# A Winograd down product moved behind the last attention mix, and the last output quarters stored in another order

**Profiler page.** How to read it: one execution, slowest core, us unless ns; L and a number is a source line. 1 busy time by engine, 2 the same in 40 slices (tenths; PEclk the granted TensorE clock), 3 DMA queues, 4 the chain that set the end, 5 groups by cost and what they waited for, 6 DMA issues and landing times.

```text
span 198.2 us, 3493 instructions
## 1 busy us (share of the span) xinstructions
PE 191.0 (96%) x1279; PEld 118.0 (60%) x1279; DVE 144.8 (73%) x339; ACT 104.9 (53%) x176; POOL 102.6 (52%) x97
## 2 busy tenths in 40 slices
PE   7999999999999999999999999999999999999990
PEld 2459675874444445864488446854584488644870
DVE  1687989888993368859997669689895596236952
ACT  4589866669912253969740044969531431076400
POOL 1399987672799931552267523522537621023581
PEclk9999999999999999999999999999999999999998
DMA  6999995295509305568900613749100056600006
GB/s 216 328 424 282 224 386 105 57 266 109 106 0 315 112 0 106 103 220 134 278 13 3 212 38 68 141 182 192 19 5 0 0 106 109 212 0 0 3 0 212
DMA packets 38001, 26.19 MB, mean 132 GB/s; under 512 B 32225, under 2 KB 35297, under 8 KB 36705
## 3 DMA queue, kind: packets, MB, share of 16 engines
q1 hardware_dynamic: 37984, 25.98, 47.7%
HBM read 13.91 MB, written 4.19 MB: 91 GB/s over the span
## 4 chain that ended last, share of the span: by engine, by line
PE 80%; DVE 8%; DMA 4%; ACT 3%; POOL 1%; issue 1%; SPq 1%; DVEq 0%; ACTq 0%
PE big L346 18%; PE big L347 18%; PE big L348 18%; PE big L572 5%; PE big L571 5%; PE big L570 5%; DMA ctx_sb<-in_ctxT 2%; PE big L500 2%; PE big L504 2%; PE big L501 2%; DVE y_hl L1019 2%; PE big L404 1%; DMA wqkb<-in_WqkbT 1%; DVE wup_lo L1025 1%; DVE row_max L943 1%; PE big L352 1%
## 5 line engine op out<-in xcount | busy, mean ns | idle before, releaser
L762 ACT ACTIVATE x<-x,neg_mean 128x512 f32<-128x512 f32 x16 | 11.5, 720 | 35.9 <-DVE neg_mean L1014 35.9
L348 PE MATMUL big<-attnT,xT_lo 128*128 128x512 f16 (+2 forms) x84 | 26.0, 321 | 0.0
L347 PE MATMUL big<-attnT,xT_hi 128*128 128x512 f16 (+2 forms) x84 | 26.0, 321 | 0.0
L346 PE MATMUL big<-attnT,xT_hi 128*128 128x512 f16 (+2 forms) x84 | 25.9, 321 | 0.0
L1287 POOL TENSOR_TENSOR rstd<-var,minus_half 128x1 f32<-128x1 f32 x16 | 12.1, 762 | 24.8 <-DVE neg_mean L1014 24.8
L348 PE MATMUL big<-yT,wup_lo 128*128 128x512 f16 x60 | 22.7, 379 | 0.0
L347 PE MATMUL big<-yT,wup_hi 128*128 128x512 f16 x60 | 22.7, 379 | 0.0
L346 PE MATMUL big<-yT,wup_hi 128*128 128x512 f16 x60 | 22.7, 379 | 0.0
L1275 POOL TENSOR_TENSOR xT_lo<-xT_sb,xT_hi 128x1024 f16<-128x1024 f32 x8 | 16.9, 2133 | 6.0 <-ACT xT_hi L710 6.0
L346 PE MATMUL big<-wexp_hl,yT 128*128 128x248 f16 (+3 forms) x64 | 18.8, 294 | 0.3 <-DVE x L1005 0.3
L347 PE MATMUL big<-wexp_hl,yT 128*128 128x248 f16 (+3 forms) x64 | 18.8, 294 | 0.0
(11 more groups left out here) (194 smaller groups left out, 514.2 us busy)
## 6 DMA issues: line engine op xcount, KB each, us to landing
x_sb<-in_x SPq DMA_DIRECT2D x4, 1024.0 KB, 5.8
out<-base SPq DMA_DIRECT2D x15, 256.0 KB, 2.5
xT_sb<-in_xT SPq DMA_DIRECT2D x3, 1024.0 KB, 5.2
ctx_sb<-in_ctxT SPq DMA_DIRECT2D x4, 512.0 KB, 5.2
wexp<-in_Wexpg SPq DMA_DIRECT2D x1, 1040.0 KB, 12.3
xT_sb<-in_xT SPq DMA_DIRECT2D x2, 512.0 KB, 7.9
wup<-in_WupT SPq DMA_DIRECT2D x1, 1024.0 KB, 13.5
wdown<-in_WdownT SPq DMA_DIRECT2D x1, 1024.0 KB, 8.2
```

What stands on the lines that cost most here:

```text
L346: pe.matmul(bank_out, lhs_hi(k), rhs_hi(k), start=(k == 0), stop=False)
L347: pe.matmul(bank_out, lhs_hi(k), rhs_lo(k), start=False, stop=False)
L348: mm = pe.matmul(bank_out, lhs_lo(k), rhs_hi(k), start=False, stop=(k == n - 1))
```

**Timings so far.**

| what | before |
|---|---|
| median of the runs | 200.06 us |
| profiled execution, its own time | 200.17 us |
| its span | 198.2 us |
| PE busy | 191.0 us (96%) |
| DVE busy | 144.8 us (73%) |
| ACT busy | 104.9 us (53%) |
| POOL busy | 102.6 us (52%) |
| share of PE in the chain that ended last | 80% |
| `out<-base` stores, from issue to landing (median, 256 KB) | 2.5 us |

**Reference program.**

```
q = ctx @ Wq.T + bq;  k = ctx @ Wk.T + bk                  # 512 x 128 each
x = x + layernorm(x) @ softmax(q @ k.T).T                   # the "mix"
y = layernorm(x)
shared = relu(y @ W_up.T) @ W_down.T                        # "up", then "down"
route  = sum(softmax(top2(y @ W_gate.T)))                   # 8 gates
x = x + shared + route * (y @ W_expert)
```

**Patch.** Four things change.

- PE: all seven products of batch 2 stand behind the last batch's mix.
- ACT and DVE: the batch 2 steps that read those products (the first and second sum, the adds of M5 and M2) move behind the last batch's norms; POOL's adds of U1 and U2 for batch 2 move behind the last batch's `total_shift`.
- Last batch: M1 is added to its quarter by DVE straight from its bank, so POOL makes three adds and not four there. POOL's order of the quarters is c21, c22, c12 in all batches; DVE adds M7 to c21 and c22, then M3, then M4.
- Last batch's stores: c11, c22 and the first row tile of c21 go through SyncE's queue, c12 and the second row tile of c21 through ACT's.

```diff
 def store(b):                                     # SyncE
-    store_vector(b, c12, out_stored[1], 5)
-    store_vector(b, c22, out_stored[3], 6)
+    if b == B - 1:
+        store_vector(b, c11, out_stored[0], 4)
+        store_vector(b, c22, out_stored[3], 6)
+        store_vector(b, (slice(0, 1), second), out_stored[2], 8)
+        return
+    store_vector(b, c12, out_stored[1], 6)
+    store_vector(b, c22, out_stored[3], 5)
     store_pool(b, c11, out_stored[0], 4)
-    for t in (0, 1) if b == B - 1 else ():
-        store_vector(b, (slice(t, t + 1), second), out_stored[2], 7 + t)
-    if b < B - 1:
-        store_vector(b, c21, out_stored[2], 7)
+    store_vector(b, c21, out_stored[2], 7)
...
     elif n == M7:                                 # PE, in down
         pe.wait_ge(tsum_split, past * 4 + 3)
         pe.wait_ge(usum_ready[0], past + 1)
+        if b == B - 1:
+            pe.wait_ge(part_added, past * NV + 3)
...
     # M4, in down
         if b == B - 1:
-            pe.wait_ge(part_added, past * NV + 3)
+            pe.wait_ge(part_added, past * NV + 4)
...
     if b == 1:
         down(b, range(NM))
-    else:
-        down(b, range(0, 4))
 mix(3, (0, 1, 2, 3))
-down(2, range(4, NM))
+down(2, range(NM))
 expert(3, (0, 1, 2))
...
     for t in range(LT):                           # ACT
         norm(b, t)
+    if b == B - 1:
+        first_usum(b - 1)
...
-    first_usum(b)
+    if b != B - 2:
+        first_usum(b)
     tsum_high(b, 3)
+for (rows, cols), stored, n in ((c12, out_stored[1], 7), ((slice(1, 2), second), out_stored[2], 9)):
+    act.wait_ge(part_added, (B - 2) * NV + n)
+    act.dma_start(out[B - 1, :, rows, cols], base[:, rows, cols]).then_inc(stored, 16)
...
 def add_m5(b):                                    # DVE
     add_product(*c22, pair(M5))
     add_product(*c12, pair(M5))
+    if b == B - 1:
+        dve.wait_ge(usum_ready[0], b)
+        add_product(*c11, pair(M1))
...
 def add_last(b):
-    add_m7(b, c21, 2)
+    add_m7(b, c21, 1)
+    add_m7(b, c22, 2)
     add_m3(b)
-    add_m7(b, c22, 3)
     add_m4(b)
...
     y_low(b, 2)                                   # DVE, last batch
     y_low(b, 3)
+    add_m5(b - 1)
+    second_usum(b - 1)
+    add_m2(b - 1)
     add_last(b - 1)
...
     hidden_sum_low(b, 2)
-    add_m5(b)
+    if b != B - 2:
+        add_m5(b)
+        second_usum(b)
     hidden_sum_low(b, 3)
-    second_usum(b)
-    add_m2(b)
+    if b != B - 2:
+        add_m2(b)
...
 def add_usums(b):                                 # POOL
-    add_usum(1, *c12)
     add_usum(1, *c21)
     add_usum(1, *c22)
-    pool.wait_ge(part_added, (b - 1) * NV + 3)
-    add_usum(0, *c11)
+    add_usum(1, *c12)
+    if b < B - 1:
+        pool.wait_ge(part_added, (b - 1) * NV + 3)
+        add_usum(0, *c11)
...
     if b + 1 < B:
         xT_low(b + 1)
+    else:
+        add_usums(b - 1)
     for i in range(4):
         hidden_sum(b, i)
-    if b == B - 2:
-        power1(b + 1)
-    add_usums(b)
-    if b + 1 < B - 1:
+    if b != B - 2:
+        add_usums(b)
+    if b + 1 < B:
         power1(b + 1)
```

More of the change, by code:

```diff
@@ L1099, in add_m5 @@
                 add_product(*c12, pair(M5))
+                if b == B - 1:
+                    dve.wait_ge(usum_ready[0], b)
+                    add_product(*c11, pair(M1))
             def add_m2(b):
+                if b == B - 1:
+                    dve.wait_ge(part_added, (b - 1) * NV + 3)
                 dve.wait_ge(down_ready, (b - 1) * NM + M2 + 1)
@@ L1111, in add_m3 @@
                 dve.wait_ge(down_ready, (b - 1) * NM + M3 + 1)
-                dve.wait_ge(usum_added, (b - 1) * NU + 1)
+                dve.wait_ge(usum_added, (b - 1) * NU + 3)
                 add_product(*c12, pair(M3))
             def add_m4(b):
-                dve.wait_ge(part_added, (b - 1) * NV + 4)
+                dve.wait_ge(part_added, (b - 1) * NV + (4 if b < B - 1 else 5))
                 if b < B - 1:
```

**Predicted.** PE was taken to bound the kernel, busy without a gap from 100 to 187 us. The sum was 200.06 + 2.65 (later expert product) - 1.0 (end) = 201.7 us, range 200.7 to 202.7.

**After the run.** Run time went up by 1.6%.

The changed kernel takes 203.48 us (median of 4 runs, 202.84 to 204.17); the kernel before, timed beside it, 200.24 us. The ratio is 1.0157, with a 95% interval of 1.0121 to 1.0194: 3.2 us slower.

A forecast was written before the change was run, and what follows sets the result against it.

The forecast's parts named there:

- PE gains nothing from the move: Third batch's last products on PE: moving four behind the mix removes no PE work and fills no gap.
- A pause ahead of M7, from the norms on ACT: PE before M7: waits for ACT's first sum behind the last norm, starts at about 161.0, stands still 2.5 us.
- the last batch's expert product 2.65 us later: Last batch on PE: expert product starts at about 165.0 instead of 162.38 us, and all of the batch follows.
- the start of the last batch's third residual: Last batch's normalization: third residual at about 154.7 instead of 159.20 us, 4.5 us earlier.
- The variance: Last batch's normalization: without the third batch's adds on DVE's path, ready 2.1 us earlier, at 147.4.
- the first residual: Last batch's normalization on DVE: starts at 148.55 us, limited by POOL's power and no longer by the mix.
- From the first residual to the third: Last batch on DVE: two residuals at 1.86 us pitch and two low parts, no longer late behind POOL's adds.
- M3's further wait for the M5 adds: PE before M3: waits for the M5 adds, now behind the last low part, another 0.1 to 0.2 us.
- The gain at the end: Last adds and stores: DVE's last add stays about 1.4 us behind PE; two store queues give 0.9 to 1.1 us back.
- The clock: PE's pause ahead of M7: if it cost TensorE its granted clock, the time would be near 203 us.

**Why the direction was right and the size half of it.**

**The main cause.** The change made the kernel 3.2 us slower because it put the readers of the third batch's products behind the last batch's normalization on ACT and DVE, and PE cannot pass those readers. Of the seven half-size products of that batch's down product the fifth, M7, writes the bank that the first, M1, held, and the sixth, M3, the bank of the second, M5. So M7 waits until ACT has turned M1 into a first sum, and M3 until DVE has added M5. In the changed kernel's profile PE stands idle 2.91 us ahead of M7 for the first sum on ACT. With only the readers moved ahead, all seven products still behind the mix, the kernel took 199.85 us, against 203.48. With only the products moved back and the readers left late it took 207.2 us. So it is the place of the readers, not of the products. With the first sum alone moved ahead, the pause moved to M3, which waits for the M5 adds on DVE (3.03 us), and the time stayed at 203.74 us.

**PE gains nothing from the move: right.** It was said that PE was busy without a gap, so that putting work behind the mix could fill nothing. Its busy time was 191.0 us before and 191.7 after.

**A pause ahead of M7, from the norms on ACT: right in kind, too small.** The forecast was a pause of 2.5 us and the last batch's expert product 2.65 us later; measured were 2.91 us of pause and 3.2 us, the 0.2 us by which this execution ran later left out (M7 could have begun at 158.66, and before it began at 158.45). The term that was mis-sized is the start of the last batch's third residual (the mix's result added to x, in four row tiles): 154.7 us was forecast, 155.44 measured; the 5.66 us from there to the end of the last norm came as forecast (161.10). The 0.74 us have three parts.

- The variance, with which this normalization starts, was ready at 147.54 where 147.4 was forecast. These 0.14 us lie within the 0.2 us of the later execution.
- From there to the first residual DVE stood idle for 1.54 us, where the forecast had 1.15 (147.4 to 148.55): 0.39 us. The row names PE as the releaser, but the last product of the mix's first tile had begun at 145.43; of what this residual waits for besides, POOL's power came last, and it ended by its record at 148.63, 0.45 us before the residual. What fills the 0.45 us no row shows; before the change the same residual began 0.25 us behind the recorded end of the power.
- From the first residual to the third it took 6.36 us, where the forecast had 6.15: 0.21 us. Two residuals at 1.86 us and two low parts (0.74 us, and 0.67 from the second's start to the residual) leave 1.0 us of the forecast for waits, and the second low part alone waited 1.24 us for ACT. Behind that wait is POOL's power, which took 1.04 us beside the first low part on DVE and 0.54 us beside the residual. The kernel before has the same wait of 1.24 us at its fourth low part, so its trace could have given this price.

On that slow power the Trainium skill has a rule, in "SBUF — State Buffer", section "Who interferes with whom": a DVE instruction with two SBUF inputs contends with a GpSimd instruction that reads SBUF, and one with at most one SBUF input, outside DVE's two-port modes, does not. The trace agrees: the low part reads `x` and `y_hl`, both in SBUF, and the power beside it took 1.04 us; when the M5 adds, which read PSUM and `base`, stood in that place, the last power took 0.54 us.

**M3's further wait for the M5 adds: right.** 0.1 to 0.2 us was forecast; M3 began at 163.14 where it could have begun at 163.04.

**The gain at the end: failed.** It was said that DVE's last add is held by POOL's third add as before, that it so keeps its distance behind PE, and that the two store queues give 0.9 to 1.1 us back. The stores gave back 0.8 us: from the last add to the end of the span it took 3.18 us, and 3.95 before. But the last add moved 0.4 us away, and "as before" was a misreading. Before, DVE's last five adds ran from 191.66 to 194.25 us, starting 0.1 us behind the end of POOL's second add (189.06 and two of 1.24 us). In the changed kernel the last three start at 196.67, 0.1 us behind POOL's third. The change also put the last hidden subtraction on DVE (192.31 to 192.98) beside POOL's first add, which then took 1.69 us in the chain, while the two after it took 2.46 us together. That subtraction, too, reads SBUF twice. No run moved the subtraction alone, but with the end changed alone POOL's first add took 1.68 us again. In that run the kernel took 200.22 us, beside 200.31 before, a ratio of 0.9991 (0.9966 to 1.0015): a gain of 1.0 us is outside that interval.

**The clock: named, but left outside the range.** The prediction held that PE's pause could cost the granted clock and that the time would then be near 203 us, while its sum had the clock at nothing and the range ended at 202.7. In two of the changed kernel's four runs the mean clock was 0.986, and these took 204.17 and 203.64 us; in the other two it was 1.00, at 203.32 and 202.84 us, 0.8 us less in the mean. In the profiled execution, with a pause of 2.91 us, the clock stayed at 1.00; in the run with the first sum moved alone, with a pause of 3.03 us, it fell to 0.50 and M3 took 1.2 us longer. That run's rows place the fall in the pause; for the changed kernel's own two runs it is inferred from their means.

The terms now add up as 200.24 + 3.2 (pause) - 0.4 (end: 0.4 lost, 0.8 gained in the profile) + 0.4 (half of 0.8, from the clock) = 203.4 us, against 203.48 measured and 201.7 forecast. So of the 1.8 us that the forecast was short, 0.6 are the gain at the end, 0.55 the pause, 0.4 the clock and 0.2 the kernel before, which took 200.06 us in the forecast and 200.24 beside the changed kernel. No one of the three steps alone makes up the difference.

**What to carry to other kernels.**

When products move on a PE without gaps, follow their readers: the bank that a later product reuses, and the engine, in its fixed order, that reads it. A reader placed behind a chain of other engines (here residual, power, norm, low part) makes PE wait for the whole chain, and moving one of two such readers only moves the wait. In an estimate of such a chain, price POOL beside each DVE instruction by rows with the same neighbour, and count a pause of PE at both clocks.

**What the runs showed of the hardware.**

- Pauses of PE of nearly the same length can keep or lose the clock. A pause of 2.91 us in the changed kernel left it at 1.00; one of 3.03 us, with the first sum alone moved ahead, took it to 0.50, and the products behind the pause began at that rate. In the pause of 5.66 us, with only the products put back, it fell too, and the products up to 167 us ran at 0.50. The Trainium skill, in "TensorE: Matmul & The Clock Gate", Part 1, says of the activity gate, from kernels measured there, that it passes half of the pulses or all of them and nothing between. The trace agrees: the full stretches here show 0.50 and 1.00, and 0.55, 0.73 and 0.79 stand only in stretches in which it changed.
- POOL's tensor add of 128 x 512 takes 1.23 us (half of 2.46) beside DVE adds that read PSUM, and 1.69 us when it starts beside a DVE subtraction of two SBUF operands. Both engines lose: with the readers moved ahead, POOL's four adds and DVE's two low parts, also with two SBUF operands, ran at the same time and took 5.84 and 2.42 us, where four adds took 4.96 us before and one low part in the changed kernel 0.75 us.
